# A vision-transformer layer in fp32: the tokens' rows 128 to 191 multiplied unsplit over half of TensorE's rows, two chunks at a time

## What was changed

Rows 128 to 191 of tokens and weights are no longer split. They stay fp32, the tokens twice (`xlow`, partitions 0 to 63 and 64 to 127), the weights with one chunk of a pair in either half (`wql`, `wvl`), and one unsplit matmul per chunk runs over 64 partitions, those of a pair in different halves and banks. Queries and keys are so made in pairs of chunks, and a pair waits until both banks are copied out. Biases of queries and keys are added by ScalarE as it copies (four copies of 222 columns a pair, where two of 444 were); that of the values is multiplied by the output weights once (`bo_job`) and added to the output bias. The pad rows' stores are cut in groups of 2, 3 and 3, the loads of tiles 6, 7 and 8 ahead of and between them. The first tile's data and the embedding weights are loaded in two parts each, the weights by ScalarE's queue, and the products of zeros at the start are 5, not 11. Loads of the experts' weights and their splitting are placed elsewhere.

```diff
-        WHI, WLO, WHH, WL1 = range(4)
-        with nc.sbuf_tensor("wpq", [P, 4, 2 * HD], fp32r) as wpq, nc.sbuf_tensor("wpv", [P, 4, HD], fp32r) as wpv:
+        WHI, WLO = range(2)
+        with (nc.sbuf_tensor("wpv", [P, 2, HD], fp32r) as wpv, nc.sbuf_tensor("wvl", [P, HD // 2], fp32) as wvl,
+              nc.sbuf_tensor("xlow", [P, NIT, W2T], fp32) as xlow, nc.sbuf_tensor("wpq", [P, 2, 2 * HD], fp32r) as wpq,
+              nc.sbuf_tensor("wql", [P, 2, HC // 2, P], fp32) as wql):
             pass
         w2s = sb("w2s", [P, E, KH, D])
-        W2E = 4 * 2 * HD // (KH * D)
-        assert 4 * 3 * HD <= E * KH * D
+        W2V = 2
+        assert W2V * KH * D >= 5 * HD // 2 + W2T + 16 and E * KH * D >= 15 * HD // 2 + NPAD + 32
+        def x1(i):
+            return xlow[:, NIT - 1 - i, :]
...
-                sp.dma_start(wtok[:, :, :], tok_wt[:, :, :]).then_inc(ld_tokw, 16)
-                load_x(0)
+                sp.dma_start(xin[0][:, 0:KH0, :], xt[0, :, 0:KH0, :]).then_inc(head_x, 16)
+                sp.dma_start(xin[0][:, KH0:KF, :], xt[0, :, KH0:KF, :]).then_inc(x_in[0], 16)
                 sp.dma_start(rowb, row_bias[:, :]).then_inc(ld_rowb, 16)
                 sp.dma_start(ident[:, :], ident_in[:, :]).then_inc(ld_ident, 16)
-                sp.dma_start(braw, b_qkv.rearrange("(p k) -> p k", p=96)).then_inc(ld_bqkv, 16)
                 load_x(1)
...
-                            sp.dma_start(wlow[r * D1:(r + 1) * D1, :], w_qkv[P:D, :]).then_inc(ld_wlow, 16)
-                        sp.wait_ge(bhl_done, 1)
-                        for m in range(2):
-                            sp.dma_start(bqkv_split[m, :].rearrange("(p k) -> p k", p=96), bhl[:, m, :]).then_inc(bhl_w, 16)
+                            rows, c0 = slice(r * D1, (r + 1) * D1), 2 * HD + r * HD // 2
+                            low = w_qkv[P:D, 0:2 * HD].rearrange("k (c r e) -> k c r e", r=2, e=P)
+                            sp.dma_start(wql[rows, :, :, :].rearrange("k n c e -> k (n c) e"), low[:, :, r, :]).then_inc(ld_wlow, 16)
+                            sp.dma_start(wvl[rows, :], w_qkv[P:D, c0:c0 + HD // 2]).then_inc(ld_wlow, 16)
...
-                    if t == 12:
-                        sp.wait_ge(v_full, 28)
+                    if t == 8:
+                        sp.wait_ge(v_full, 12)
                         sp.dma_start(w1a[:, :, :], w1[0:P, :, :]).then_inc(ld_w1a, 16)
...
                 next_rows(5)
+                next_rows(6)
                 sp.wait_ge(tables, 2)
-                pad_rows(0, E // 2)
-                next_rows(6)
-                pad_rows(E // 2, E)
-                for t in range(7, NEARLY):
+                pad_rows(0, 2)
+                next_rows(7)
+                pad_rows(2, 5)
+                next_rows(8)
+                pad_rows(5, E)
+                for t in range(9, NEARLY):
...
-                    for part, rows, off in ((XHI, P, 0), (XH1, D1, P), (XHL, D1, P)):
-                        last = nc.scalar.copy(xp[0:rows, i, part, cols], bank[6 + t % 2][0:rows, off:off + TT])
-                    last.then_inc(xt_out, 1)
-                def qk_evac(i, c):
-                    act.wait_ge(qk_full, i * HC + c + 1)
-                    nc.scalar.copy(qk[:, c, :, :].rearrange("p a t -> p (a t)"), bank[c % 2][:, 0:2 * W2T]).then_inc(qk_out, 1)
+                    src = bank[6 + t % 2]
+                    nc.scalar.copy(xp[:, i, XHI, cols], src[:, 0:TT])
+                    nc.scalar.copy(x1(i)[0:D1, cols], src[0:D1, P:P + TT])
+                    nc.scalar.copy(x1(i)[D1:P, cols], src[0:D1, P:P + TT]).then_inc(xt_out, 1)
+                def qk_evac(i, p):
+                    act.wait_ge(qk_full, i * NC2 + p + 1)
+                    for c in (2 * p, 2 * p + 1):
+                        for n in range(2):
+                            nc.scalar.activation(qk[:, c, n, :], bank[c % 2][:, n * W2T:(n + 1) * W2T], ACT.Identity,
+                                                 bias=bcol[:, n * HC + c:n * HC + c + 1]).then_inc(qk_out, 1)
                 def v_evac(t):
+                    act.wait_ge(v_full, 2 * t + 2)
                     for b in range(2):
-                        act.wait_ge(v_full, 2 * t + b + 1)
                         nc.scalar.copy(vs[t % 2][:, b * H // 2:(b + 1) * H // 2, :],
                                        bank[b][0:TT, 0:HD // 2].rearrange("p (h e) -> p h e", e=DH)).then_inc(v_out, 1)
...
+                act.dma_start(wtok[:, 0:KH0, :], tok_wt[:, 0:KH0, :]).then_inc(head_w, 16)
+                act.dma_start(wtok[:, KH0:KF, :], tok_wt[:, KH0:KF, :]).then_inc(ld_tokw, 16)
+                act.wait_ge(ld_bcol, 16)
...
+                        nc.vector.tensor_copy(zt[0][:, :, :], bcol[:, 2 * HC:3 * HC].rearrange(
+                            "p (c o) -> p c o", o=1).to_broadcast([P, HC, TT])).then_inc(bvrep_done, 1)
...
                     if i == 0:
                         dve.wait_ge(ld_bo, 16)
+                        dve.wait_ge(bo_full, 1)
+                        nc.vector.tensor_tensor(bo[:, :], bank[7][0:TT, 0:D], bo[:, :], ALU.add).then_inc(bo_done, 1)
+                        dve.wait_ge(bo_done, 1)
                         residual(0)
                         residual(1)
...
-                    if i >= 8:
-                        for n in range(2) if i == 8 else range(3, 5):
-                            low_a(n)
+                    if 7 <= i <= 9:
+                        low_a(2 * i - 14)
...
                 def embed(t):
                     n, j = divmod(t, 2)
-                    if j == 0:
+                    if t == 0:
+                        pe.wait_ge(head_x, 16)
+                        pe.wait_ge(head_w, 16)
+                    elif j == 0:
                         pe.wait_ge(x_in[n % NX], 16 * (n // NX + 1))
                     if t == FIRSTS:
-                        pe.wait_ge(qk_out, HC - 1)
+                        pe.wait_ge(qk_out, 2 * HC)
                     elif t >= 2:
                         pe.wait_ge(h_done, t - 1)
                     for k in range(KF):
+                        if t == 0 and k == KH0:
+                            pe.wait_ge(ld_tokw, 16)
+                            pe.wait_ge(x_in[0], 16)
...
-                STEPS = ((WHI, XHI, P), (WLO, XHI, P), (WHI, XLO, P), (WHH, XHL, P), (WL1, XH1, D1 + 2))
-                def qk_proj(i, c):
-                    if c >= 2:
-                        pe.wait_ge(qk_out, i * HC + c - 1)
+                STEPS = ((WHI, XHI), (WLO, XHI), (WHI, XLO))
+                HALVES = (slice(0, D1), slice(D1, P))
+                def qk_proj(i, p):
+                    if p >= 1:
+                        pe.wait_ge(qk_out, 2 * i * HC + 4 * p)
                     elif i >= 1:
-                        pe.wait_ge(v_out, 4 * (i - 1) + c + 1)
-                    b = c % 2
+                        pe.wait_ge(v_out, 4 * (i - 1) + 2)
+                    for c in (2 * p, 2 * p + 1):
+                        for n in range(2):
+                            cols = slice(n * HD + c * P, n * HD + (c + 1) * P)
+                            for m, (w, x) in enumerate(STEPS):
+                                mm(bank[c % 2][:, n * W2T:(n + 1) * W2T], wpq[:, w, cols], xp[:, i, x, :],
+                                   start=(n == 0 and m == 0), stop=False, skip_group_check=(n == 1))
                     for n in range(2):
-                        cols = slice(n * HD + c * P, n * HD + (c + 1) * P)
-                        for m, (w, x, rows) in enumerate(STEPS):
-                            last = mm(bank[b][:, n * W2T:(n + 1) * W2T], wpq[0:rows, w, cols], xp[0:rows, i, x, :],
-                                      start=(m == 0), stop=(m == len(STEPS) - 1))
+                        for r, rows in enumerate(HALVES):
+                            last = mm(bank[r][:, n * W2T:(n + 1) * W2T], wql[rows, n, p, :], x1(i)[rows, :],
+                                      start=False, stop=True, skip_group_check=(n == 1))
                     last.then_inc(qk_full, 1)
                 def v_proj(t):
                     i, j = divmod(t, 2)
+                    if t == 0:
+                        pe.wait_ge(qk_out, 2 * HC)
+                    elif j == 0 or i == LASTP:
+                        pe.wait_ge(v_out, 2 * t)
+                    else:
+                        pe.wait_ge(qk_out, 2 * (i + 2) * HC)
+                    toks = slice(j * TT, (j + 1) * TT)
+                    cols = [slice(b * HD // 2, (b + 1) * HD // 2) for b in range(2)]
                     for b in range(2):
-                        if t == 0:
-                            pe.wait_ge(qk_out, HC - 1 + b)
-                        elif j == 0 or i == LASTP:
-                            pe.wait_ge(v_out, 2 * (t - 1) + b + 1)
-                        else:
-                            pe.wait_ge(qk_out, (i + 2) * HC - 1 + b)
-                        cols = slice(b * HD // 2, (b + 1) * HD // 2)
```

(151 more changed lines are left out.)

16 lines of the change are left out of this document (4 added, 12 removed).

## The computation

```python
h = einsum('blf,hf->blh', patches, W) + b            # 768 -> 192
h = concat([cls_tok, h], axis=1)                      # 37 tokens an image
n = layernorm(h)
q, k, v = (einsum('bsd,hde->bshe', n, W_X) + b_X for X in 'QKV')   # 192 -> 12 x 64
pattern = softmax(where(causal, -1e5, q @ k / 8))
h = h + einsum('bqhe,hed->bqd', pattern @ v, W_O) + b_O
n = layernorm(h)
top 2 of 8 experts by softmax(n @ gate_w + gate_b), their two probabilities scaled to sum 1
h = h + sum over the two of p * (gelu(n @ w1[e] + b1[e]) @ w2[e] + b2[e])
```

## Baseline

| | before |
|---|---|
| time, median of 3 (lowest to highest) | 559.45 us (558.88 to 559.88) |
| the profiled execution: its time, its span | 560.96 us, 559.2 us |
| TensorE matmul busy | 535.7 us, 96% |
| VectorE, ScalarE, GpSimd busy | 374.5, 244.5, 181.4 us |
| line 1195, projections of queries and keys (660 steps) | 83.0 us busy |
| line 1211, projections of values (220 steps) | 44.0 us busy |
| TensorE busy in 180 to 220 us | 40.00 of 40 us, granted clock 1.00 |
| TensorE busy in 340 to 400 us | 52.96 of 60 us, mean granted clock 0.94 |
| chain of waits that ended last, by engine | PE 74%, VectorE 13%, issue 4%, DMA 2% |

### One profiled run, no edit

The page is one execution under the profiler, slowest core; times in us unless marked ns, Lnnn a source line. Parts: engine busy times, 40 slices in busy tenths (PEclk is TensorE's granted clock), DMA queues, the critical chain, the costliest instruction groups (busy, mean ns, idle before and its releaser), DMA issues.

```text
span 559.2 us, 13353 instructions
## 1 busy us (share of the span) xinstructions
PE 535.7 (96%) x4367; PEld 515.3 (92%) x4368; DVE 374.5 (67%) x1115; ACT 244.5 (44%) x555; POOL 181.4 (32%) x211
## 2 busy tenths in 40 slices
PE   9999999999999999999999999599999999999991
PEld 9989989999999999999999888499999999999991
DVE  3896788678888878778797975365455554555440
ACT  1453355646556554555455563123333333333330
POOL 6332100141414325141423426632333333333332
PEclk9999999999999999999999999989999999999997
DMA  8882047010101011250107412522233322333321
GB/s 323 199 281 78 1 88 150 8 33 12 33 7 34 15 25 33 79 191 8 32 12 244 173 27 52 97 39 42 41 45 45 47 43 42 42 43 44 44 31 15
DMA packets 26511, 39.18 MB, mean 70 GB/s; under 512 B 7740, under 2 KB 23130, under 8 KB 25690
## 3 DMA queue, kind: packets, MB, share of 16 engines
q1 hardware_dynamic: 14206, 25.72, 15.9%
q0 software_dynamic: 11968, 8.09, 10.8%
q10 hardware_dynamic: 288, 4.72, 2.3%
HBM read 27.55 MB, written 10.88 MB: 69 GB/s over the span
## 4 chain that ended last, share of the span: by engine, by line
PE 74%; DVE 13%; issue 4%; POOL 3%; ACT 2%; DMA 2%; SPq 1%; POOLq 0%; DVEq 0%
PE bank L1368 14%; PE bank L1195 9%; PE bank L1171 7%; PE bank L1289 5%; PE bank L1353 4%; PE bank L1211 4%; PE bank L1274 3%; PE bank L1230 3%; PE bank L1262 3%; PE bank L1343 3%; PE bank L1345 3%; PE bank L1344 3%; PE bank L1346 3%; PE bank L1347 3%; DVE rinv L839 2%
## 5 line engine op out<-in xcount | busy, mean ns | idle before, releaser
L498 POOL DMA_INDIRECT out<-yout,idx x44 | 68.1, 1547 | 128.9 <-ACT yout L640 99.4
L1368 PE MATMUL bank<-w2s,hidt 128*128 x528 | 94.6, 330 | 1.3 <-ACT hidt L635 0.8
L1368 PEld LDWEIGHTS bank<-w2s,hidt 128*128 128x128 f32 x528 | 88.5, 192 | 2.1 <-issue 1.8
L450 POOL DMA_INDIRECT queue<-xr,sli x44 | 63.1, 1434 | 65.7 <-issue 63.4
L1195 PE MATMUL bank<-xpar,wpq 128*128 128x222 f32 (+1 forms) x660 | 83.0, 279 | 0.4 <-issue 0.2
L1195 PEld LDWEIGHTS bank<-xpar,wpq 128*128 128x128 f32 (+1 forms) x660 | 76.7, 192 | 1.9 <-ACT qk L579 0.5
L1015 DVE TENSOR_TENSOR ysum<-bank,b2s 128x192 f32<-128x192 f32 x44 | 15.7, 358 | 80.2 <-PE bank L1368 80.0
L630 ACT ACTIVATE hid<-bank 128x384 f32<-128x384 f32 x88 | 38.4, 488 | 70.0 <-PE bank L1347 70.0
L579 ACT COPY qk<-bank 128x444 f32<-128x444 f32 x66 | 34.9, 529 | 49.4 <-PE bank L1195 49.1
L640 ACT ACTIVATE yout<-ysum,xq 128x192 f32<-128x192 f32 x44 | 20.1, 456 | 78.3 <-DVE ysum L1015 78.3
L1289 PE MATMUL bank<-wo,zt 128*111 128x192 f32 x264 | 46.6, 327 | 0.8 <-ACT zt L599 0.8
(11 more groups left out here) (203 smaller groups left out, 1037.6 us busy)
## 6 DMA issues: line engine op xcount, KB each, us to landing
wb<-in_xt SPq DMA_DIRECT2D x11, 666.0 KB, 7.5
xq<-queue SPq DMA_DIRECT2D x44, 97.0 KB, 1.9
w1bs<-in_w SPq DMA_DIRECT2D x2, 1536.0 KB, 15.0
w1as<-in_w SPq DMA_DIRECT2D x1, 3072.0 KB, 10.7
w2s<-in_w ACTq DMA_DIRECT2D x1, 2880.0 KB, 12.0
out<-h SPq DMA_DIRECT2D x21, 83.2 KB
w2s<-in_w ACTq DMA_DIRECT2D x1, 1728.0 KB, 6.5
wb<-in_w_qkv SPq DMA_DIRECT2D x1, 1152.0 KB, 10.1
```

The costliest lines, as they stand in the source:

```text
L450: nc.gpsimd.indirect_dma_start(out=queue[:, :], out_offset=bass.IndirectOffsetOnAxis(sli[p][0:rows, c:c + 1], 0), in_=xr[p][0:rows, j, k, ...
L498: nc.gpsimd.indirect_dma_start(out=acc[:, :], out_offset=bass.IndirectOffsetOnAxis(idx[u][:, :], 0), in_=yout[u][:, :], in_offset=None, bo ...
L1368: last = mm(bank[y_bank(t)][:, 0:D], hidt[:, k, :], w2_f[:, bass.ds(e * (KH * D) + k * D, D)], start=(k == 0), stop=(k == KH - 1))
```

## Timing with the edit

Change in run time: +3.9%.

| | before | after |
|---|---|---|
| time, median of 4 (lowest to highest) | 559.66 us (558.88 to 562.04) | 582.28 us (580.92 to 582.6) |
| ratio, 95% interval | | 1.0392, 1.0357 to 1.0428 |
| span of the profiled execution | 559.2 us | 578.7 us |
| TensorE matmul, weight loads busy | 535.7, 515.3 us | 546.6, 495.9 us |

The account below looks back on a forecast made before the run. TensorE was taken as the bound in attention and its projections. Costs of +16.8 us less gains of 9 gave about +8; with 4 us off for coinciding waits, 563.0 us, range 551.0 to 570.0.

Parts of the forecast that it names:

- ScalarE's copies: Attention rounds: the next pair waits until ScalarE empties both banks, 0.6 us in each of nine rounds, +5.4 us.
- the gate: Attention: the gate waits behind the same ScalarE copies as the next pair of chunks, +2 us.
- waits that fall together: Attention: some of the 9.7 us of new waits coincide with waits already there, 4 us taken off.
- the first round: First attention round: the bias product of the output and its late sum cost +2.3 us.
- The arithmetic: Attention projections: a pair takes 2.28 us, not 2.24 (33 pairs, +1.4); a value projection 2.02, not 1.76 (22 times, +5.7).
- the 13 to 14 of the prediction: Heads: 24 half-height passes, 1.41 us to the next group, read as about 13 to 14 passes of 0.097 us.
- Loading tile 6 ahead of the pad stores: Load of tile 6: removes TensorE's 5.21 us stand and the lower clock behind it (about 2.6 us), -7 us.
- First loads halved: Start of the kernel: loading the first data in halves saves 1 us.
- Fewer weight subtractions in late rounds: Late rounds: fewer subtractions for the weights save 1 us.

## Looking back

### Why the prediction was wrong

It said slower, 563 us in a range up to 570; the kernel takes 582.3, ratio 1.0392 (1.0357 to 1.0428). The side was right, the size was not: the step that failed is the price of the waits that two chunks at a time bring. The sum had 5.4 us for ScalarE's copies, 2 for the gate and nothing for VectorE, less 4 for waits that fall together: 3.4 us, and 2.3 for the first round. Two chunks at a time with the old arithmetic cost 19.4 us.

**Main cause.** Making queries and keys two chunks at a time costs 1.9 us of a round's 2.8, without any half-height matmul, because TensorE then stands twice a round: for ScalarE's copies of both banks, and for VectorE's layer norm. Steps between kernels, each measured on the chip: a round of attention takes 24.67 us before; 25.54 with only the chunks' places changed (566.7 us, 6.7 more); 26.56 with pairs, both banks waited for and four copies each, but the old arithmetic (578.6 us, 19.4 more); 27.47 in the changed kernel. So 0.87 us come from the places, 1.02 from the pairs' copies, 0.91 from the arithmetic. Eight such rounds account for 22.4 of the 28.7 us that the changed kernel loses in attention; it gains 1.6 ahead of attention and 7.6 behind it.

**The wait for ScalarE's copies (predicted 0.6 us in nine rounds).** The stop seen is 0.59 us in the changed kernel. That this met the forecast was luck, as two sizes were off and cancelled: four copies with a bias take 1.46 us, not the 1.0 and 0.25 ahead of it that I read from a plain copy of 222 columns, and the transposes in between take 0.96, not 0.7. With pairs made in the old arithmetic, where the transposes take 0.78, the stop was 0.76 us and the round grew by 1.02, as the 20 steps behind the stop took 2.50 us in place of 2.24. With two plain copies of 444 columns (0.97 us) in their place, which leave out the biases, the changed kernel took 576.8 us (ratio 1.0293, 1.0252 to 1.0334), the stop fell to 0.15 us and the round by 0.44. The Trainium skill, TensorEngine Tiling (Array Packing), PSUM Bottleneck, says that tiling speeds up TensorE but not PSUM evacuation. The traces agree: half height took a pair's eight unsplit passes from 1.51 us to 0.95, and the pair's four copies took 1.46 us either way.

**The wait for VectorE (not predicted).** I looked for a wait of the gate behind copies, 2 us in all, and did not follow VectorE; the gate doesn't wait in the changed kernel. From the end of the output projection to the normed rows VectorE takes 3.4 us. Before, four chunks and four transposes, 4.9 us of TensorE, covered that, and even a wait of 1.15 us for GpSimd that VectorE had in that stretch; with two pairs of the three placed ahead, 2.7 us are left. The stop is 0.75 us in eight of nine rounds and 1.03 in the other, and the first transpose behind it takes 0.31 us where it took 0.10. Moving only the places in the kernel before gave a stop of 0.80 us and 0.87 us a round.

**Taking 4 us off for waits that fall together was wrong.** The two waits follow one another along one chain, so they add. One other order was tried: with the output projection ahead of the second pair both were gone, but a stop of 0.98 us stood ahead of the third pair and one of 0.17 ahead of the gate, and the kernel took 580.1 us, the same as the changed one within the intervals. Only 0.4 us of other work was left between the second pair and the third there.

**The first round (predicted 2.3 us).** From 1.6 us ahead at the first scores to 2.4 behind at the second round, 4.0 us: a stop of 1.22 us between the first two pairs there, where I had counted only the bias product and its sum, and the bias product's 2.1 us. A stop of 1.10 for the transposes' copies is mostly not new: two stops of 0.54 and 0.32 us stood there before.

**The arithmetic (predicted 7.1 us).** Too low: by its own terms, 0.04 us a pair and 0.26 a value projection, it is 0.64 us a round, and 0.91 was measured although both stops were a little shorter. Eight half-height passes of 222 columns take 0.95 to 0.98 us against the predicted 0.94, and 1.51 over the whole height. Four of 384 columns take 0.83, not 0.96. What I left out is the price of changing between half and whole height: the eight transposes behind a value projection take 0.96 us in place of 0.78, and return to 0.78 when the same matmuls run over the whole height. With it a value projection costs 0.30 us more, close to the 0.26 predicted, but a pair 0.24 and not 0.04. The Trainium skill, TensorEngine Tiling (Array Packing), Key Properties, states that changing the tiling mode drains TensorE. The traces agree that a change costs time, 0.18 us for going into half-height work and out again. The kernel before already showed it, with 1.30 us for the first chunk behind the heads and 1.12 for the next, and the heads themselves point to it: their 1.41 us are 14.5 passes of 0.097 and not the 13 to 14 of the prediction.

**The gains that could be read were right.** Loading tile 6 ahead of the pad stores: predicted 7 us, seen 7.6 in the changed kernel (its lag falls from 27.1 to 19.5 us) and 5.3 alone (553.98 us, ratio 0.9906, 0.9873 to 0.9938). First loads halved: predicted 1 us, seen 1.3, together with the smaller number of products of zeros. Fewer weight subtractions in late rounds were put at 1 us; no run isolates them.

Not settled: why the pads give 7.6 us in the changed kernel and 6.1 alone when both are read from timelines (the 5.3 us are of medians).

### What to carry to other kernels

When work is batched so that a step frees both of its buffers at once, count for every such step how much other work TensorE has until the next, against the whole copy (here 1.0 us of transposes against 1.46), and count it again for every other engine whose result is awaited a fixed number of steps later: moving two chunks ahead of a projection uncovered 3.4 us of VectorE's work, which 4.9 us of TensorE's had covered and 2.7 did not. Before replacing three split steps by an unsplit matmul over half of the rows, add the passes and the switches: 20 steps of 0.112 us are 2.24 us, and 12 of them, 8 passes in 0.95 us and 0.18 us for the switches are 2.47, a loss although the halves overlapped. An independent gain in the same diff (the pad stores) hides part of such a loss, so it should be timed alone.

### What the runs showed of the hardware that was not expected

Four half-height passes of 384 columns took 0.83 us, against 1.29 over the whole height, a factor of 1.55, where passes that overlap only across two matmuls would have given 4 to 3, or 1.33. For the eight of 222 columns (0.95 against 1.51, a factor of 1.6) that count of 8 to 5 held. With the 0.18 us of the switches counted in, the factors are 1.28 and 1.34, so these runs don't tell a closer overlap from a smaller price of the switch. A ScalarE activation with a bias column on 222 columns took 446 ns in the mean and four in a row 1.45 us, while a plain copy of 222 columns took 349 ns and the next instruction started 0.24 us later.
